# Two of a chunk's eight rows get their constant from TensorE, 24 tiles find their destinations' degrees by one-hots, and the source ring is one pair smaller

**Profile.** The page is one execution under the profiler, slowest core; times in us unless marked ns, Lnnn a source line. Parts: engine busy times, 40 slices in busy tenths (PEclk is TensorE's granted clock), DMA queues, the critical chain, the costliest instruction groups (busy, mean ns, idle before and its releaser), DMA issues.

```text
span 1274.6 us, 16668 instructions
## 1 busy us (share of the span) xinstructions
PE 755.4 (59%) x3665; PEld 511.0 (40%) x3665; DVE 1049.4 (82%) x3727; ACT 869.1 (68%) x2192; POOL 956.4 (75%) x995
## 2 busy tenths in 40 slices
PE   3775000021122222232219999999999999999991
PEld 1442000010011111121106776776667767766670
DVE  6999999999999999999976666666676666666673
ACT  3797887778778777788875555556555555665553
POOL 7777777777777777777767777777777777777775
PEclk9898555555566666666659999999999999999996
DMA  8577999999999999999862333333444334434321
GB/s 296 175 274 252 369 416 372 389 397 334 381 371 351 394 349 355 354 342 346 324 247 87 105 109 111 116 115 114 119 119 118 119 117 121 120 118 120 115 93 68
DMA packets 87516, 292.93 MB, mean 230 GB/s; under 512 B 29265, under 2 KB 43962, under 8 KB 62584
## 3 DMA queue, kind: packets, MB, share of 16 engines
q1 hardware_dynamic: 32072, 116.46, 26.3%
q10 hardware_dynamic: 14368, 102.81, 19.5%
q0 software_dynamic: 40976, 72.60, 18.7%
HBM read 168.19 MB, written 128.72 MB: 233 GB/s over the span
## 4 chain that ended last, share of the span: by engine, by line
DVE 48%; PE 41%; DMA 4%; POOL 3%; ACT 2%; issue 2%; SPq 0%; ACTq 0%; POOLq 0%; DVEq 0%
PE ps L911 22%; DVE bst L724 19%; DVE xy L690 16%; PE ps L883 7%; PE ps L872 7%; DVE mv L699 4%; DMA out_dram<-xd,six 3%; PE ps L896 3%; DVE oh_lo L668 3%; POOL out_dram L420 2%; PE ps L905 2%; ACT xy L471 1%; DVE oh_hi L666 1%; DVE rstd L733 1%; PE ps L863 1%
## 5 line engine op out<-in xcount | busy, mean ns | idle before, releaser
L409 POOL DMA_INDIRECT look<-degree_root_table,tix x394 | 373.0, 947 | 120.2 <-issue 120.2
L471 ACT ACTIVATE xy<-xy,nmr,rstd 128x256 f32<-128x256 f32 (+1 forms) x783 | 404.3, 587 | 72.4 <-DVE nmr L713 68.9
L911 PE MATMUL ps<-w_sb,ab 128*128 128x256 f32 x1584 | 386.0, 399 | 0.0
L872 PE MATMUL ps<-xs,match 128*1 128x256 f32 x394 | 123.8, 397 | 436.8 <-ACT xs L528 278.6
L911 PEld LDWEIGHTS ps<-w_sb,ab 128*128 128x128 f32 x1584 | 305.5, 198 | 65.3 <-issue 24.6
L724 DVE BATCH_NORM_STATS2 bst<-xy 128x6 f32<-128x256 f32 (+1 forms) x783 | 266.1, 401 | 0.0
L420 POOL DMA_INDIRECT out_dram<-xd,six x197 | 198.3, 1007 | 64.9 <-issue 53.6
L390 POOL DMA_INDIRECT xs<-in_x_dram,rix x197 | 194.6, 988 | 60.8 <-issue 57.3
L690 DVE TENSOR_TENSOR xy<-xy,ps 128x2048 f32<-128x2048 f32 x98 | 222.9, 2274 | 0.0
L401 POOL DMA_INDIRECT xd<-in_x_dram,rix x182 | 174.2, 957 | 55.5 <-issue 55.5
L872 PEld LDWEIGHTS ps<-xs,match 128*1 128x1 f32 x394 | 17.3, 80 | 488.9 <-issue 488.4
(11 more groups left out here) (81 smaller groups left out, 926.2 us busy)
## 6 DMA issues: line engine op xcount, KB each, us to landing
xy<-in_x_dram SPq DMA_DIRECT2D x97, 1024.0 KB, 8.8
out_dram<-xy ACTq DMA_DIRECT2D x97, 1024.0 KB, 8.4
kr<-edge_keys SPq DMA_DIRECT2D x99, 128.0 KB, 3.2
look<-degree_root_table,tix POOLq DMA_INDIRECT x394, 6.0
xs<-in_x_dram,rix POOLq DMA_INDIRECT x197, 2.9
out_dram<-xd,six POOLq DMA_INDIRECT x197, 2.4
xd<-in_x_dram,rix POOLq DMA_INDIRECT x182, 2.9
xy<-in_x_dram SPq DMA_DIRECT2D x1, 672.0 KB, 8.8
```

What stands on the lines that cost most here:

```text
L409: nc.gpsimd.indirect_dma_start(look[:, t, k:k + 1], None, table, bass.IndirectOffsetOnAxis(ap=tix[:, t, k:k + 1], axis=0)).then_inc(s_look ...
L471: ins = nc.scalar.activation(xy[0:pc, slot, r, :], xy[0:pc, slot, r, :], ACT.Identity, scale=rstd[0:pc, slot, r:r + 1], bias=nmr[0:pc, slo ...
L872: nc.tensor.matmul(ps_c, match[:, t // 2 % NM, t % 2, 0:1], xs[:, t % KX, :], start=True, stop=True).then_inc(s_csum, 1)
L911: last = nc.tensor.matmul(acc, ab[:, q % NA, m, h, k, :], w_sb[:, m, k, :], start=False, stop=(h == 1 and m == 1 and k == KB - 1))
```

**Timings so far.**

| what | us |
|---|---|
| median of three runs (1277.37 to 1277.71) | 1277.41 |
| the profiled execution | 1276.38 |
| its span in the trace | 1274.6 |
| busy: TensorE matmul / VectorE / ScalarE / GpSimd | 755.4 / 1049.4 / 869.1 / 956.4 |

**Computes.**

```python
out_deg = jnp.maximum(segment_sum(ones, src, N), 1.0)
in_cnt  = segment_sum(ones, dst, N)
t1  = x @ W1
msg = t1[src] + x[src] * x[dst] @ W2
msg = msg / (sqrt(out_deg[src]) * sqrt(out_deg[dst]))[:, None]
agg = segment_sum(msg, dst, N)
embed = where(in_cnt[:, None] > 0, t1 + agg, 0) + b
embed = leaky_relu(embed, 0.01)
embed = embed / max(norm(embed), 1e-12)
out = layernorm(x + embed)
```

**Change tried.** From chunk 11 on, VectorE adds the constant to six rows of eight. TensorE makes the other two in PSUM: the constant from three bf16 parts, then the rows by a product with the identity; ScalarE copies them back at the head of its dense step. For tiles 168 to 191, GpSimd no longer looks up the destination's degree: TensorE multiplies one-hots of the low digit with the counts (two f16 parts), VectorE picks the high digit's column, ScalarE takes the root. The PSUM bank for these two rows comes from the sums, which have one bank in place of two until the dense part ends. The source ring has 19 pairs in place of 20, with a lead of 27 in place of 28.

```diff
+    FIRST_T = LS + 4
+    GT = 3
+    BY_T = range(168, 192)
-    XP, DP = 20, 34
+    XP, DP = 19, 34
-    XLEAD, DLEAD = 28, DP - 2
+    XLEAD, DLEAD = 27, DP - 2
+    look_step = {}
+    for i in range(len(BY_T)):
+        n = LS + 13 + 3 * i
+        while ("pair", (n - FIRST_PAIR) // EVERY) == order[order.index(("dense", n)) + 1]:
+            n += 1
+        look_step[n] = i
-        ps_s, ps_x, ps_c = ps[0:2], ps[2], ps[6][0:1, 0:D]
+        ps_x, ps_c = ps[2], ps[6][0:1, 0:D]
+        ps_t, ps_look = ps[1], ps[6][:, 0:HI]
+        both = pairs_in - 2
+        ps_s = [ps[0] if q <= both else ps[(q - both) % 2] for q in range(PAIRS)]
 ...
 # GpSimd, look_up(g)
                 for t in range(LT * g, min(LT * (g + 1), USED)):
-                    for k in range(2):
+                    for k in range(1 if t in BY_T else 2):
 ...
 # ScalarE, dense_step(c), ahead of dense_norm(c - 2, 0, R - 3)
+                if with_t(c):
+                    act.wait_ge(s_added_t, count_t(c))
+                    nc.scalar.activation(xy[:, c % NX, R - RT:R, :].rearrange("p r d -> p (r d)"), ps_t[:, :],
+                                         ACT.Copy).then_inc(s_copied_t, 1)
 ...
 # VectorE, clip()
+                setup(nc.vector.tensor_copy(counts[:, :, 0, 0:HI], root[:, :, :]))
+                nc.vector.tensor_tensor(counts[:, :, 1, 0:HI], root[:, :, :], counts[:, :, 0, 0:HI],
+                                        ALU.subtract).then_inc(s_counts, 1)
+            def low_one_hots(j):
+                dve.wait_ge(s_low_k, 16 * (j + 1))
+                if j >= 1:
+                    dve.wait_ge(s_looked, GT * j)
+                for m in range(2):
+                    last = nc.vector.tensor_scalar(low_oh[:, m, :], low_k[:, :], low_at[:, m:m + 1], None, ALU.is_equal)
+                last.then_inc(s_low_oh, 1)
+            def find(i):
+                dve.wait_ge(s_looked, i + 1)
+                nc.vector.scalar_tensor_tensor(out=ps_look, in0=hi_row[:, 0:HI], scalar=hi_of[:, i:i + 1], in1=ps_look,
+                                               op0=ALU.is_equal, op1=ALU.mult,
+                                               accum_out=found[:, i:i + 1]).then_inc(s_found, 1)
 # VectorE, dense_step(c)
+                if c + 1 in look_step and look_step[c + 1] % GT == 0:
+                    low_one_hots(look_step[c + 1] // GT)
+                if c - 1 in look_step:
+                    find(look_step[c - 1])
-                    rows = xy[0:pc, slot, 0:rc, :]
+                    ra = rc - RT if with_t(c) else rc
+                    rows = xy[0:pc, slot, 0:ra, :]
 ...
 # VectorE, row_sums(c, first, last)
+                    if last == R and with_t(c):
+                        dve.wait_ge(s_copied_t, count_t(c))
 ...
 # TensorE, sums(t)
-                if h == 0 and q >= 2:
-                    pe.wait_ge(s_ab, q - 1)
+                if h == 0 and q >= 1:
+                    pe.wait_ge(s_ab, q if q <= both else q - 1)
 ...
+            def add_constant(c):
+                if count_t(c) > 1:
+                    pe.wait_ge(s_copied_t, count_t(c) - 1)
+                pe.wait_ge(s_load[c % NX], 16 * (c // NX + 1))
+                nc.tensor.matmul(ps_t[:, :], ones3[:, :], cst3[:, :, :].to_broadcast([3, RT, D]), start=True, stop=False)
+                nc.tensor.matmul(ps_t[:, :], ident[:, :], xy[:, c % NX, R - RT:R, :].rearrange("p r d -> p (r d)"),
+                                 start=False, stop=True).then_inc(s_added_t, 1)
+            def look_up(i, n):
 ...
+                for m in range(2):
+                    for k in range(2):
+                        last = nc.tensor.matmul(ps_look, low_oh[:, m, at:at + P], counts[:, m, k, 0:HI],
+                                                start=(m == 0 and k == 0), stop=(m == 1 and k == 1))
+                last.then_inc(s_looked, 1)
             for kind, n in order:
                 if kind == "pair":
                     pair_step(n)
+                    continue
+                if with_t(n + 1):
+                    add_constant(n + 1)
+                if n in look_step:
+                    look_up(look_step[n], n)
```

More of the change, by code:

```diff
@@ L65, in gnn_resnorm @@
     assert PL * RL == LEFT and PL <= P
+    RT = 2
     HT = 5
@@ L103, in gnn_resnorm @@
             order.append(("pair", (c - FIRST_PAIR) // EVERY))
+    look_step = {}
[4 more added lines that the diff above has]
+        look_step[n] = i
+    assert len(look_step) == len(BY_T)
     pairs_in = sum(1 for kind, _ in order if kind == "pair")
@@ L112, in gnn_resnorm @@
     table = nc.dram_tensor("degree_root_table", (TABLE, 1), F32).ap()
+    low_keys = nc.dram_tensor("low_digits", (len(BY_T) * P,), F16).ap()
     keys = nc.dram_tensor("edge_keys", (TILES * P,), F32).ap()
@@ L132, in gnn_resnorm @@
         ones3 = sb("ones3", [3, P], BF16)
-        bias3 = sb("bias3", [3, 2, D], BF16)
-        cols = sb("cols", [P, 3, TILES])
+        bias3 = sb("bias3", [3, 1, D], BF16)
+        cst3 = sb("cst3", [3, 1, D], BF16)
+        key = sb("key", [P, TILES])
         tix = sb("tix", [P, TILES, 2], I32)
@@ L142, in gnn_resnorm @@
         lk_p = sb("lk_p", [P, 2, LT])
+        counts = sb("counts", [P, 2, 2, HC], F16)
+        hi_row = sb("hi_row", [P, HC], F16)
+        low_at = sb("low_at", [P, 2])
+        hi_of = sb("hi_of", [P, len(BY_T)])
+        low_k = sb("low_k", [P, GT * P], F16)
+        low_oh = sb("low_oh", [P, 2, GT * P], F16)
+        found = sb("found", [P, len(BY_T)])
         xy = sb("xy", [P, NX, R, D])
@@ L164, in gnn_resnorm @@
             iota_i = sb("iota_i", [P, LO + HC], I32, stack=shared)
+            cols = sb("cols", [P, 3, TILES], stack=shared)
+            low_i = sb("low_i", [P, P], I32, stack=shared)
+            low_h = sb("low_h", [P, P], F16, stack=shared)
+            low_at_i = sb("low_at_i", [P, 2], I32, stack=shared)
             bb = sb("bb", [P, D], stack=shared)
@@ L170, in gnn_resnorm @@
             split_h = sb("split_h", [1, 3, D], BF16, stack=shared)
+            split_c = sb("split_c", [1, 3, D], BF16, stack=shared)
             rows_i = sb("rows_i", [P, 3, 2, P], I32, stack=shared)
@@ L222, in gnn_resnorm @@
         s_bias3 = sem("s_bias3")
+        s_split_c = sem("s_split_c")
+        s_cst3 = sem("s_cst3")
         s_first = sem("s_first")
@@ L230, in gnn_resnorm @@
         s_clip = sem("s_clip")
+        s_counts = sem("s_counts")
+        s_low_h = sem("s_low_h")
+        s_low_keys = sem("s_low_keys")
+        s_low_at = sem("s_low_at")
+        s_low_k = sem("s_low_k")
+        s_low_oh = sem("s_low_oh")
+        s_looked = sem("s_looked")
+        s_found = sem("s_found")
+        s_found_all = sem("s_found_all")
+        s_look_t = sem("s_look_t")
         s_root = sem("s_root")
@@ L236, in gnn_resnorm @@
         s_added = sem("s_added")
+        s_added_t = sem("s_added_t")
+        s_copied_t = sem("s_copied_t")
         s_bst = sem("s_bst")
@@ L276, in parts, with looks_in, looked_before, pairs_before @@
             return (PL, RL) if c == CHUNKS else (P, R)
+        def looks_in(g):
+            n = 0
+            for k in range(g, -1, -NL):
+                tiles = range(LT * k, min(LT * (k + 1), USED))
+                n += 2 * len(tiles) - sum(1 for t in tiles if t in BY_T)
+            return n
+        def looked_before(kind, n):
+            at = order.index((kind, n))
+            return sum(1 for k, c in order[:at] if k == "dense" and c in look_step)
+        def pairs_before(n):
+            at = order.index(("dense", n))
+            return sum(1 for k, _ in order[:at] if k == "pair")
+        def with_t(c):
+            return FIRST_T <= c < CHUNKS
+        def count_t(c):
+            return c - FIRST_T + 1
         def is_chunk(c):
@@ L335, in _ @@
             for k in range(3):
-                for h in range(2):
-                    sp.dma_start(bias3[k:k + 1, h, :], split_h[0:1, k, :]).then_inc(s_bias3, 16)
+                sp.dma_start(bias3[k:k + 1, 0, :], split_h[0:1, k, :]).then_inc(s_bias3, 16)
             sp.wait_ge(s_rows_f, 2)
@@ L342, in _, with load_low_keys @@
             sp.dma_start(keys[0:P].rearrange("(t e) -> t e", e=P), rows_k[REST - 1:REST, 1, :]).then_inc(s_keys, 16)
+            sp.wait_ge(s_low_h, 1)
+            first = BY_T[0] - (TOP + 1)
+            sp.dma_start(low_keys[:].rearrange("(t e) -> t e", e=P), low_h[first:first + len(BY_T), :]).then_inc(s_low_keys, 16)
+            def load_low_keys(j):
+                if j == 0:
+                    sp.wait_ge(s_low_keys, 16)
+                else:
+                    sp.wait_ge(s_low_oh, j)
+                sp.dma_start(low_k[:, :], low_keys[j * GT * P:(j + 1) * GT * P].rearrange("(o e) -> o e", o=1)
+                             .to_broadcast([P, GT * P])).then_inc(s_low_k, 16)
+            sp.wait_ge(s_split_c, 1)
+            for k in range(3):
+                sp.dma_start(cst3[k:k + 1, 0, :], split_c[0:1, k, :]).then_inc(s_cst3, 16)
             def dense_step(c):
```

(85 more changed lines are left out.)

**Predicted.** VectorE was taken to set the pace up to about 665 us, with gapless indirect DMAs behind, so the dense part's end counts. 1277 - 28 (net VectorE gain) + 37 (root stalls) = 1286 us, range 1264 to 1301.

**Outcome.** Slower: a run takes 3.0% more time than it did.

| | us |
|---|---|
| median before, in the same session (1276.34 to 1277.71) | 1277.39 |
| median after (1313.49 to 1317.68, four runs) | 1316.25 |
| ratio, with its 95% interval | 1.0303 (1.0284 to 1.0323) |
| span of the profiled execution after (before: 1274.6) | 1313.5 |
| busy after: TensorE matmul / VectorE / ScalarE / GpSimd | 979.7 / 1027.3 / 904.6 / 934.1 |

A forecast was written before the change was run, and what follows sets the result against it.

The forecast's parts named there:

- What counts is when the dense part ends: Up to about 665 us VectorE sets the pace; behind that 463 indirect DMAs of about 1.29 us run without gaps.
- The 24 lookups taken off GpSimd lie in its slack: Dense part: GpSimd's lookups end at 662.6, its first scatter waits until 667.9; some 30 us taken away lie in slack.
- The stall that the single bank makes behind a pair step: Sums wait for `ab`, delaying ScalarE's second carry and root: VectorE stalls 2.7 to 4.7 us in ten pair steps, 37 us.
- the upper bound: Pair steps at TensorE's low clock: sums take twice 1.16 us, the root comes at 619.4, a stall of 4.7 us.
- The failed step: Adding up the total: the only wait charged was VectorE's stall for the root in ten pair steps, 37 us.
- the sum: Whole kernel: 1277 us, less 28 of net gain, plus 37 of stalls, makes 1286.
- VectorE's own work, a net gain of 28 us: Dense steps: the shorter add gains 0.54 us in 87 steps, 47 us; picks and one-hots cost 19 us together.
- The transfers may eat some of the gain: Plain dense steps would need over 400 GB/s, where they move 384 at a DMA share of 0.99; no us given.
- ScalarE's copy "just fits": Dense step: ScalarE's added copy of 0.6 us fits into its 0.96 us of waiting at this place.

**Why the prediction had the sign right and the size wrong.**

The kernel became slower by 39 us, to 1316.25, and the forecast was 1286 with a range up to 1301. The main cause is the PSUM bank that the adds took from the sums. With that one bank TensorE's sums wait for VectorE's product of the same pair step, the carried sum and ScalarE's second carry queue up behind them, and the root that VectorE waits for comes late. The same bank taken from the kernel before costs 25 us by itself (1302.91), and in the changed kernel a mere change of order, the carried sum ahead of the waiting sums, gives 25 us back (1290.91).

- **What counts is when the dense part ends: right.** The first scatter moved by 36.6 us, the span by 38.9.
- **The 24 lookups taken off GpSimd lie in its slack: right.** GpSimd stood idle 74.2 us between its last lookup and its first scatter.
- **The stall that the single bank makes behind a pair step: right in kind, and near in size.** It was put at 2.7 to 4.7 us in each of ten pair steps, 37 us with their mean. (The times it was worked out from, a root at 617.7 to 619.4 us that was wanted at 615.3, give 2.4 to 4.1 us.) VectorE's waits for ScalarE's root behind these ten steps were 2.7 to 4.2 us, 34.4 us together, and 25.9 us in the kernel before with nothing but the bank taken. TensorE's clock was low for the sums there, as the upper bound had it: in the changed kernel they took 1.9 to 2.1 us in nine of the ten steps, where before the change eight of the ten had run in 1.16, close behind products.
- **The failed step: the sum has this stall as the only wait that the change brings.** It had no term for what stands in TensorE's queue behind the pair step's 16 products: the next chunk's add and the lookup. In the longest of these steps ScalarE waited 2.3 us more for the add and VectorE 3.2 us more for the lookup. Behind the pair steps VectorE's picks waited 10.0 us in all: 2.1 to 3.2 us each in three steps in which the products took 6 us, 0.7 and 0.8 us in two in which they took 3.72. The twelve steps behind pair steps lost 47.7 us net of what the shorter add saves there. Moving the lookups alone to other steps won nothing (1318.83), since ScalarE's copy waits behind the same products. Of the 30 us between forecast and result these picks are 10, the waits for loads below 8, setup and ring 7; the rest is spread over smaller waits, three more for the root among them.
- **VectorE's own work, a net gain of 28 us: right.** The add takes 0.53 us less in 86 steps, a pick adds 0.53 us to a step, a pair of one-hots 0.54; together 28.6 us. But the 74 steps that do not stand behind a pair step should have won 27 us of it and won 16.1. Nearly 8 of these 11 us are missing ahead of the first pair step, and they belong to the next point.
- **The transfers may eat some of the gain: so it came out, though the sum had no term for it.** Chunks 11 to 34 took 125.7 us, before 126.0, where VectorE's own work would allow about 118 (23 steps of 4.95, five picks and two pairs of one-hots). VectorE's three waits there, 7.3 us, each follow a wait of TensorE for a load. The wait goes through TensorE, which wants a chunk one step sooner than VectorE did; the timeline after, at chunk 20:

```profile
199.51 0.58 PE L1081 MATMUL ps<-cst,ones 3*128 3x512 bf16 x1 [5.16 <-DMA xy<-in_x_dram]
...
201.89 1.51 PE L1097 MATMUL ps<-counts,low_oh 128*128 128x391 f16 x4
...
203.44 0.63 DVE L810 SCALAR_TENSOR_TENSOR ps<-hi_row,hi_of,ps 128x391 f32<-128x391 f16 x1 [3.08 <-PE ps L1097]
```

TensorE waits 5.16 us for the load and VectorE 3.08 us for the lookup behind it. Between 180 and 250 us the kernel moves 385 GB/s at a DMA share of 1.00, before 384 at 0.99; without the lookups it moved 395 there. Whether the load could have come sooner, with more chunks loaded ahead, was not tried.

- **ScalarE's copy "just fits": true, with nothing to spare.** ScalarE's copy, eight rows and root come to 5.13 us a step. In the changed kernel VectorE's steps come to the same on average, 4.95 us with a pick in every third, so ScalarE kept up, but it could not make good a delay within its waits as it had before. Without lookups a plain step takes these 5.13 us, though VectorE would need 4.95.
- **Setup and the smaller source ring, left out of the sum: 7 us.** 4.7 us are lost ahead of chunk 11: 1.8 us ahead of the first chunk's add and 2.9 us in the step in which the counts are clipped and now also split into two f16 parts. The two more indirect DMAs behind the first scatter are 2.6 us.

The lookups, with their setup and the smaller ring, cost 28 us by themselves (1305.86 with all rows added by VectorE and two banks for the sums) for a relief of GpSimd that nothing could use. Leaving them out gave back 15 to 17 us in the changed kernel with the carried sum ahead (1274.39, from 1290.91), and 9 us in the kernel as changed (1306.96), where they overlap with the stalls.

The two rows of 256 floats fill a bank of 512. The free half of the constant's bank would have held one of them, but VectorE reads that bank at every add: the Trainium skill, "PSUM — Partial Sum Buffer", section "PSUM bank collisions raise a hardware error", says that two engines must not be on one bank and partition quadrant at once, different columns included. No run here shows it.

**What to carry to other kernels.**

When work moves to an engine that has idle time, look at its queue in order and at the buffer that the new work takes: a buffer taken from a producer that ran ahead turns slack into a wait, here 25 us for one PSUM bank. Before paying for relief of an engine, see in its timeline whether the time can be used at all; 24 lookups off GpSimd only lengthened a pause. Work put into an in-order queue behind a long block, here the adds and lookups behind 16 products, can come late by that block. If an order of steps ties three engines, the next longest one caps the gain: without lookups, 0.53 us off VectorE was worth 0.35 us a step at most, since ScalarE's own work came to 5.13 us with its new copy.

**What the runs showed of the hardware.**

TensorE's clock stayed at the low level through a stretch in which TensorE was busy 35.8 of 70 us, in pieces of about 2.7 us a step: the granted clock was 0.52, against 0.50 in the kernel before, where TensorE was idle there.

```profile
180.00:250.00 70.00, 35.82 (x51) 9.54 (x52) 64.66 (x249) 59.47 (x126) 53.03 (x56) 0.52 1.00 385
```

```profile
180.00:250.00 70.00, 0.00 (x0) 0.00 (x0) 70.00 (x245) 55.21 (x116) 52.92 (x57) 0.50 0.99 384
```

The columns are: stretch, its length, busy us of PE, PEld, DVE, ACT and POOL, granted clock, DMA share, GB/s. An fp32 product with the identity for 512 columns, as two matmuls, took 2.08 us there, and 1.12 us at the full clock right behind the products. The 16 products of a pair step, fp32 and 256 columns each, took 3.72 us at the full clock.
